# Unused TensorE matmuls behind each step in the first and the last iteration of a 36-step pipeline

## The edit

A helper of the PE's program issues three matmuls of the 128x128 float32 identity with itself into a PSUM tile (`rowmax`) that holds nothing of use in these two iterations. It acts only where a stream is alone in its iteration: "local" in the first, "final" in the last. It is called in 23 places of "local" and 13 of "final", each ahead of the next step's waits: 36 calls, 108 matmuls. Nothing waits for them, and nothing reads what they write.

```diff
+WARMING = 3
...
                 mm = nc.tensor.matmul
 
+                def warm(stream):
+                    if list(batches) == [stream]:
+                        for _ in range(WARMING):
+                            mm(rowmax[:, 0, 0:P], ident[:], ident[:], start=True, stop=True)
+
...
                     transpose("xn", xs["local"][:], D, T, *normed_at("xs0"))
+                    warm("local")
                     yield 6
 
                     project("pool_ms", ones_mean[:], pool[:, 1:2], P, 1, *nth("pool_sq", 1))
+                    warm("local")
                     yield 10
                     project("mem", w_mem[:], pool[:, 3:4], P, 1, *nth("pool_normed", 1))
                     for n in range(PAIRS // 2):
+                        warm("local")
                         yield 12 + 4 * n
...
                     for n in range(2):
+                        warm("local")
                         yield 28 + 2 * n
...
                     for g in range(4):
+                        warm("local")
                         yield 32 + 2 * g
...
                     for g in range(4):
+                        warm("local")
                         yield 40 + 2 * g
...
                     for n in range(2):
+                        warm("local")
                         yield 48 + 2 * n
...
+                    warm("local")
                     yield 57
...
+                    warm("local")
                     yield 62
...
                     for n, name in enumerate(("ffa", "ffg")):
+                        warm("local")
                         yield 64 + 2 * n
...
+                    warm("local")
                     yield 71
...
                     pv_rows(2)
+                    warm("final")
                     yield SHARED_TICKS["o2T"][0]
                     transpose("o2T", on["final"][:], D, T, *nth("pv2T_out", 1))
+                    warm("final")
                     yield SHARED_TICKS["out2"][0]
                     project("out2", oT["final"][:], wo2[:], T, D, *nth("o2T_out", 1))
 
+                    warm("final")
                     yield SHARED_TICKS["h3T"][0]
                     transpose("h3T", xs["final"][:], D, T, *normed_at("xs_ln3"))
                     for n, name in enumerate(("lin", "gate")):
+                        warm("final")
                         yield SHARED_TICKS[name][0]
...
+                    warm("final")
                     yield SHARED_TICKS["ff2o"][0]
...
+                    warm("final")
                     yield SHARED_TICKS["x3T"][0]
                     transpose("x3T", x6[:], D, T, *nth("x6", 1))
                     for n in range(3):
+                        warm("final")
                         yield SHARED_TICKS["sc3"][n]
...
                     for n in range(3):
+                        warm("final")
                         yield SHARED_TICKS["pT3"][n]
```

## The program it belongs to

```python
def _L0(x, mem_out, ...):            # "local" in the kernel
    pooled = rms_norm(mem_out.mean(axis=1), mem_pool_norm_w)
    mem_tok = jnp.broadcast_to((pooled @ to_mem_tokens_w)[:, None, :], (b, NM, DIM))
...
    q, k = rope(q), rope(k)          # 16 heads of 64
    scores = jnp.where(mask, einsum('bhid,bhjd->bhij', q, kf) * DH ** (-0.5), -1e+30)
    o = jnp.einsum('bhij,bhjd->bhid', softmax(scores), vf)
    x = x + o @ to_out_w
    a, g = jnp.split(rms_norm(x, ff_norm_w) @ ff_w1 + ff_b1, 2, axis=-1)
    return x + jax.nn.silu(g) * a @ ff_w2 + ff_b2
...
x = _L0(x, ctx, ...)
x = _L1(x, ctx, ctx, ...)            # cross attention, 16 heads of 8, layer norm
x = _L2(x, ctx, ...)                 # self attention, cross attention, geglu
x = _L3(x, ctx)                      # H + softmax(H F^T) F         ("final", with the end of L2)
```

## The kernel as it stood

| what | value |
|---|---|
| time, median of 3 runs | 3582.31 us (3579.66 to 3582.59) |
| the profiled execution's own time | 3584.09 us |
| its span | 3582.0 us |
| mean granted TensorE clock | 0.983 of full speed |
| PE busy, 10 to 70 us (six stretches of 10 us added) | 34.5 us |
| PE busy, 3540 to 3582 us (four stretches added) | 22.4 us |

### Profiler output for the unedited kernel

How to read it: one execution, slowest core, us unless ns; L and a number is a source line. 1 busy time by engine, 2 the same in 40 slices (tenths; PEclk the granted TensorE clock), 3 DMA queues, 4 the chain that set the end, 5 groups by cost and what they waited for, 6 DMA issues and landing times.

```text
span 3582.0 us, 116410 instructions
## 1 busy us (share of the span) xinstructions
PE 3381.0 (94%) x44960; PEld 2436.5 (68%) x44960; DVE 3010.9 (84%) x6916; ACT 2620.7 (73%) x5697; POOL 1417.4 (40%) x2028
## 2 busy tenths in 40 slices
PE   5889999999999999999999999999999999999987
PEld 3556777767777767777776777776777777676654
DVE  3678888888888888888888888888888888888863
ACT  2557777877777787777787777778777777777753
POOL 4433443433444343344443344434334444334210
PEclk8889999999999999999999999999999999999997
DMA  3244444543543453444354344444344435434431
GB/s 93 60 99 105 108 111 104 132 109 106 126 97 105 122 125 98 118 109 113 101 133 110 105 126 97 107 120 125 99 117 111 111 101 132 111 104 130 109 81 39
DMA packets 229104, 386.08 MB, mean 108 GB/s; under 512 B 120295, under 2 KB 129241, under 8 KB 228429
## 3 DMA queue, kind: packets, MB, share of 16 engines
q1 hardware_dynamic: 228556, 378.63, 41.3%
HBM read 300.72 MB, written 77.53 MB: 106 GB/s over the span
## 4 chain that ended last, share of the span: by engine, by line
PE 77%; DVE 13%; ACT 6%; issue 2%; POOL 1%; DMA 0%; SPq 0%; DVEq 0%; ACTq 0%; POOLq 0%
PE pv_acc L1705 13%; PE rowmax L1647 13%; PE unit L1688 12%; PE bank_s L1623 5%; DVE mx L2238 4%; PE bank_s L1616 4%; PE bank_l L1767 3%; PE bank_l L1751 3%; PE bank_c L1852 3%; PE bank_s L1955 2%; PE bank_s L1940 2%; ACT prob L2035 2%; ACT rope_b L2051 2%; PE bank_s L1922 2%; PE bank_l L1793 2%
## 5 line engine op out<-in xcount | busy, mean ns | idle before, releaser
L2238 DVE TENSOR_REDUCE mx<-rowmax 128x1 f32<-128x481 f32 (+3 forms) x2496 | 1551.8, 650 | 178.8 <-PE rowmax L1647 165.1
L2035 ACT ACTIVATE prob<-unit 128x400 f32<-128x400 f32 x3072 | 1411.7, 502 | 360.7 <-PE unit L1688 322.1
L1688 PE MATMUL unit<-q_stack,k_stack 128*128 128x200 bf16 x6144 | 881.0, 250 | 58.9 <-ACT prob L2035 46.2
L1647 PE MATMUL rowmax<-khi,q_rows 128*128 128x481 bf16 (+3 forms) x2496 | 842.0, 373 | 14.9 <-DVE mx L2238 10.0
L1688 PEld LDWEIGHTS unit<-q_stack,k_stack 128*128 128x128 bf16 x6144 | 517.6, 98 | 363.6 <-ACT prob L2035 151.0
L1705 PE MATMUL pv_acc<-prob,v_aug 128*9 128x100 f32 x24576 | 624.4, 250 | 2.6 <-ACT prob L2035 2.2
L1705 PEld LDWEIGHTS pv_acc<-prob,v_aug 128*9 128x9 f32 x24576 | 501.7, 91 | 115.1 <-issue 91.5
L1647 PEld LDWEIGHTS rowmax<-khi,q_rows 128*128 128x128 bf16 (+1 forms) x2496 | 240.8, 101 | 230.5 <-DVE mx L2238 121.5
L2509 POOL TENSOR_TENSOR kf<-kf,khi 128x481 f32<-128x481 f32 (+1 forms) x192 | 211.7, 1103 | 242.7 <-ACT kf L1991 230.1
L2051 ACT ACTIVATE rope_b<-bank_l 32x404 f32<-32x404 f32 x512 | 254.8, 498 | 46.4 <-PE bank_l L1751 38.6
L2535 POOL TENSOR_TENSOR wide<-rope_a,rope_b 128x100 f32<-128x100 f32 x256 | 106.2, 415 | 418.7 <-DVE rope_b L2342 411.0
(11 more groups left out here) (197 smaller groups left out, 5812.7 us busy)
## 6 DMA issues: line engine op xcount, KB each, us to landing
k_stack<-k_parts SPq DMA_DIRECT2D x1536, 90.2 KB, 3.3
ctxT<-in_ctxT SPq DMA_DIRECT2D x160, 722.0 KB, 5.3
k_parts<-khi SPq DMA_DIRECT2D x64, 361.0 KB, 3.1
k_parts<-kmid SPq DMA_DIRECT2D x64, 361.0 KB, 4.0
k_parts<-klo SPq DMA_DIRECT2D x64, 361.0 KB, 4.1
ctxN<-in_ctx_main SPq DMA_DIRECT2D x32, 704.0 KB
q_stack<-q_parts SPq DMA_DIRECT2D x768, 12.5 KB
q_stack<-mrow SPq DMA_DIRECT2D x128, 0.8 KB
```

The costliest lines, as they stand in the source:

```text
L1647: mm(rowmax[0:w, (n + L) % 2, 0:cw], flat[:, t * P:t * P + w], kpart[L, "hi"][:, at:at + cw], start=True, stop=True).then_inc(*up(f"max{L} ...
L1688: last = mm(unit[:, u % 2, i * 2 * T:(i + 1) * 2 * T], k_stack[:, p, at:at + P], qs[:, 2 * p * T:2 * (p + 1) * T], start=True, stop=True)
L2035: nc.scalar.activation(prob[ring(L, u)][:], unit[:, u % 2, 0:GROUP * T], ACT.Exp, scale=scale).then_inc(*up(f"prob{L}", 1))
L2238: v.tensor_reduce(mx[L][0:w, t, s:s + 1], rowmax[0:w, (n + L) % 2, 0:K_CUTS[s][1]], AX.X, ALU.max).then_inc(*up(f"max{L}_read", 1))
```

## Forecast, written ahead of the run

It took the first and last iteration as one engine-to-engine chain with PE at the lower clock: 12 us gained at the full clock, less about 4 us of calls, 8 in all, giving 3574 us, range 3563 to 3585.

## On the chip

The edit hardly moved the run time (-0.3%).

With the unused matmuls in both iterations the kernel took 3570.53 us (median of 8 runs, 3567.73 to 3574.93), against 3581.83 us before (8 runs). The ratio is 0.997, with a 95% interval of 0.9959 to 0.9981: 11.3 us faster. The profiled execution took 3570.82 us, its span is 3568.7 us. One number ahead has to be corrected: one more call stands before the closing product of the last iteration, so that there are 37 calls (23 and 14) and 111 matmuls; the trace has them as 222 matmul instructions of line 1604 and as many loads of weights, 116,854 instructions in all against 116,410.

A forecast was written before the change was run, and what follows sets the result against it.

The forecast's parts named there:

- The direction: Whole kernel: faster by over 0.2% at chance 0.52, within 0.2% 0.32, slower by over 0.2% 0.16.
- the range: Whole kernel's time: 3563 to 3585 us, around a forecast of 3574 us.
- 8 us were forecast for the two iterations: First and last iteration: 12 us gained at the full clock, less about 4 us of calls at the lower clock.
- 0.44 off a PE step: First and last iteration: the full clock takes 0.44 off a step's time, up to 25 us on all PE work.
- about 0.8 us of the chain at the low clock and 0.1 at the full one: Cost per call between steps, where the wait is often only about 0.6 us; nothing behind long waits.
- 4 us for both iterations: First and last iteration: total cost of calls met at the lower clock, about 4 us.
- half of the PE's work in both iterations: About half of the 34.5 and 22.4 us of PE work runs at the full clock, gaining 12 us.
- one chain: First and last iteration: one chain from engine to engine, in which the PE idles about half the time.
- the clock rises with dense work and falls in long idle: Up after stretches like PE busy 3.31 of 4 us; down in 2 to 3 us idle before softmax and in norms.
- The strongest way to slower: Clock stays low in most of both iterations; calls exceed waits by about 10 and 8 us; 3600 us.
- the forecast that such calls cost nothing: Calls behind long waits such as rope or softmax cost the chain nothing.

## Afterwards

### Why the prediction was right, and where its terms were off

The main cause of the 11.3 us is TensorE's clock in the first and the last iteration. Before, the last iteration's 41.6 us had a granted clock of 0.54, 38 us of them at the lower level; with the unused matmuls it was 0.82, 13 us at the lower level, and the iteration took 37.2 us, 36.9 in a second trace. Of the 13.3 us between the two profiled executions the two iterations hold 7.7. The direction, the range and the clock as the cause were right; the forecast was 3574 us, measured were 3570.53. That 8 us were forecast for the two iterations and 7.7 came is in part luck, as the steps below were off in both directions.

**What the full clock is worth.** The prediction took 0.44 off a PE step at the full clock. The closing product of 24 instructions went from 4.87 us to 2.86, the output projection of 16 from 3.72 to 1.96. That held.

**What a call costs.** Forecast were about 0.8 us of the chain at the low clock and 0.1 at the full one. Measured: at the low clock a call takes 1.33 us in a wait of some 0.7, about 0.65 of cost, and at the full one 0.67 to 0.69 us in waits of 0.4 to 0.7, at most 0.3. The price of a call was about right, the sum was not: the prediction gave 4 us for both iterations, and in the last alone the ten calls on the chain cost 4.5 us, as several met the low clock; the first two calls of the first iteration put its projections back by another 1.2.

**How much runs at the full clock.** The prediction took half of the PE's work in both iterations, 12 us gained before the cost of the calls: about 7.6 in the first and 5 in the last. In the last alone the kernel's own steps on the chain fell from 22.7 to 13.8 us, 8.9 us where half would be about 5. Net of the calls, the last iteration gained 4.4 us and the first 3.3, together 7.7 where 8 was forecast: the last gave more than its share, the first less.

**What else limits the first iteration.** The prediction took the first iteration for one chain in which all that TensorE saves shortens the whole. That step missed. DVE fills a tile once, in 9.69 us, between its softmax work and the residual addition behind the output projection. Before, the fill ended at 63.36 us and the projection at 64.42, so TensorE set the time of the addition. With the unused matmuls the projection ended at 57.08 us, 7.3 earlier, but the fill at 60.38, and the addition began at 60.41, only 4.05 earlier: 3.3 us of the quicker matmuls were lost in a wait for DVE. In all five traces with calls in the first iteration's short waits the addition follows the end of the fill by 0.03 to 0.04 us.

**Which calls raise the clock.** The prediction said only that the clock rises with dense work and falls in long idle. The experiments sharpen it. With only the 11 calls that stand in long waits and cost nothing, the kernel took 3580.74 us (ratio 0.9994, 0.9984 to 1.0003), at a clock of 0.58 in the last iteration. With only the 26 that stand in waits about as long as they or shorter it took 3571.99 us (0.9974), at 0.77. So nearly all of the gain came with the calls that lie on the path; whether their place or their larger number did it was not tried. The traces of the first iteration alone don't separate the two kinds: it gained 2.6 us with the long-wait calls, 4.6 with the others, 3.3 and 2.8 with all, and with none it ended 1.0 us later in one trace than in the other. And more matmuls were not better: with six a call the last iteration had only 6 us at the lower level, and took 40.5 us, since each call then exceeded its wait by 0.7 us. The kernel took 3574.48 us, 4 above three matmuls, with intervals that overlap.

The Trainium skill, in "TensorE: Matmul & The Clock Gate", section "A second HAM failure mode: psum-queue depth-cycling", describes, for a bf16 kernel, micro-idling between groups of matmuls that lets the clock swing between its two levels. This case agrees in so far as short waits matter: with 38 us of low clock in the last iteration before, calls in the waits of 0.4 to 0.8 us between PE steps brought it to 17, and calls in the long waits alone to 34. Before the change the clock did not swing there, it stayed low nearly throughout.

**What the prediction didn't see.** It counted nothing outside the two iterations. With the calls in the first iteration alone the kernel gained 7.5 us (4 to 11 by its interval), with those in the last alone 4.3 (1 to 8), which add up to 11.7, near the 11.3 of the whole. But in the traces the first iteration gained only 3.3, 2.8 and 4.0 us (whole change twice, first alone). By 150 us another 1.3, 0.1 and 1.3 had come. The last iteration gained 4.4, 4.7 and 6.8 us in the three traces with all of its calls, from the same instructions. The rest of the median's gain with the first iteration alone is not settled: the traces disagree on where it lies. The first trace of the whole change gained 3.3 us between 198 and 241 us, the trace with the calls in the first iteration alone 0.2. Where a low stretch falls in these later iterations differs from execution to execution, even for the same instructions, so one trace can't say how much of it the change brings on average.

**The other side.** The strongest way to slower was a clock that stays low, 3600 us. It did not happen in any run. With the long-wait calls alone the last iteration's clock did stay low, at 0.58, and there the forecast that such calls cost nothing held: none of them lies on the chain, and the kernel took 3580.74 us. What the calls in the short waits would cost under a clock that stays low was not seen, as they raised it.

### What to carry to other kernels

Where one engine's dependent chain leaves TensorE waiting for half a microsecond between steps, look at the granted clock and at the duration of the same instruction elsewhere in the trace before cutting work: here the same product took 2.79 us in one iteration and 4.87 in the next. Unused matmuls in the short waits bought 4.4 us of it back here, with calls that at the full clock take about as long as the wait (0.67 us); twice as many matmuls gave nothing more, and those in the long waits made no difference that could be measured. Ask then what stands next to TensorE: in the first iteration a 9.69 us fill by DVE kept back 3.3 us of what TensorE had saved. Measure such a gain in many runs, and take from a trace only what happens inside the stretch that was changed.

### What the runs showed that I had not expected

- **The length of a low stretch went with where it began.** In the second last iteration all eight traces have one. Shifted by each trace's lead over the kernel before just ahead of it, it begins at 3475.0 and 3475.1 us in two of them and lasts 20.5 us; it begins at 3476.4 to 3477.0 in the other six, and lasts 10.2. The kernel before is among the two and the one with calls in the last iteration alone among the six, though up to there their instructions are the same. Near 200 us it is alike: six traces have low stretches of 20.5 us in sum, beginning 201.6 to 203.3 us on that scale, and the two of the whole change have 6.8 us, beginning at 208.1. This is what all eight traces show; no experiment tried it, and what sets the beginning stays open.
- **The clock's column can read 1.00 where the rate is low.** Between 60 and 75 us of the kernel whose first iteration is unchanged (calls in the last alone), the window reads

```profile
60.00:75.00 15.00, 8.94 (x40) 7.36 (x36) 7.38 (x13) 2.46 (x4) 0.55 (x1) 1.00 0.17 54
```

while the chain has the steps of the feed-forward layer at the durations of the low level (the changed kernel has the last of them at 0.91 us):

```profile
67.43 1.46 PE bank_l L1809 x6
...
69.53 1.46 PE bank_l L1809 x6
...
72.62 1.61 PE bank_l L1815 x6
```

  In that trace the first stretch recorded as low begins at 113 us. At the start of these traces the durations tell the level, the column doesn't.
